# Expert weights kept raw: one load per expert, rounding moved into each slot

## The chip, the cores and the metric

The kernel runs on one core of one Trainium2 chip. The metric is the device time of one execution in microseconds (us). Five engines work side by side, each through its own instruction queue in order: PE multiplies matrices (PEld is its weight load), ACT and DVE work elementwise, POOL does small elementwise work and issues the DMAs that take their addresses from a table, SP issues most other DMAs. Semaphores order the queues among each other.

## The reference, cut to what matters

The program is a small vision tower on 64 images: patch embedding with attention, a gated attention unit, and then a mixture-of-experts layer with a shared expert, all in float32. The last layer is what the change touches:

```
logits = xf @ Wr.T                      # xf: 4096 tokens x 192
topv, idx = top_k(logits, 2)            # two of 8 experts for each token
gate_k = softmax(topv)
h   = relu(xf @ W1[e].T + b1[e])        # first layer of expert e: 192 -> 768
y   = h @ W2[e].T + b2[e]               # second layer: 768 -> 192
moe = sum over the two experts of gate * y
out = moe + 0.2 * (relu(xf @ sW1.T + sb1) @ sW2.T + sb2)    # the shared expert
```

## The kernel before, in words

**Products in parts.** A float32 product is made of rounded operands (type fp32r): hi is the value rounded, lo is the value less hi, rounded. A product x·w is hi·hi + hi·lo + lo·hi and, for the last 64 of the 192 input rows, two further matmuls on packed tiles called `both` and `rest`. So each weight block has four tiles, `hi`, `lo`, `both` and `rest` (class `Packed`), and each product is five matmuls (L139). For the weights, `hi` and `both` are rounded copies of raw slabs 0 and 1, `lo` is slab 0 less `hi`, and `rest` (97 rows) is slab 2, of which some rows are the low part and one row, a bias, is the high part.

**The stages.** The tower runs 8 groups of 512 tokens in a loop. The last group is interleaved by hand with the shared expert (function `last` on each engine), which goes over 16 halves h of 256 tokens: `hs(h)` is its first layer (30 matmuls on PE), `hs_hi_out` (ACT, L997) and `hs_lo_out` (DVE, L2011) split the result out of PSUM, `ys(h)` is its second layer (L1459, L1460), `ys_out` (DVE, L2021 and L2023) adds it to the rows of the output, which SP loads (`load_h2`) and stores (`store`). `x_hi_out` and `x_lo_out` split the input of the next half. From h = 6 on (`MIXED`) the shared expert runs alone on PE, 7.5 to 8.7 us for each half. Beside it DVE works out the routing (`pick`, L1932 writes `mask`; `rank` on PE, L1470, counts tokens for each expert), and POOL sends 64 blocks of token rows to their places in memory with addressed DMAs (L698) and then loads the second-layer weights `w2` (`load_w2`, L689).

**The experts' stage** goes over 39 slots: 32 of 256 tokens and then 7 halved ones of 128. For slot s, SP loads its rows (`load`, L559, into `x_slot`), PE turns them (`turn_x`, L1591 and L1592), ACT and DVE copy the four weight tiles of the slot's expert into `ws1` and split the turned rows (`weights_and_x`), PE multiplies (`h`: `first_product`, L1600 to L1610, then L139), ACT and DVE apply relu (L1123, L2218), and PE runs the second layer one slot behind (`y`, L1630). On PE the order is h(s), turn_x(s+1), y(s−1). DVE adds the bias (`y_out`, L2227), ACT scales by the gate (L1130), POOL adds the rows into the output with an addressed DMA (L770).

**The first-layer weights w1.** Each expert has three slabs of 128 x 768 floats in memory. `load_w1` on SP loads them with three DMAs into one of two raw buffers (`RAW_OF`); experts 0 and 1 at h = 0, the others at h = 5, 6, 7, 8, 9 and 12 (`W1_LOADS`). Before a buffer is filled again, SP waits for its last split. ACT rounds three slabs (`w1_hi_out`, L1008 to L1010) and DVE takes the low part of slab 0 (L2028) and of the rest (`rest_lo`, L1977). Experts 0 and 1 are split in `last`, expert 1 just ahead of `pick` on DVE, the others after halves 6, 7, 8, 9, 10 and 13 (`W1_SPLITS`). So in a slot all four tiles are only copied: ACT copies `hi` (L1137) and `both` (L1142), DVE copies `lo` (L2234) and `rest` (L2235). Before its first slot in the loop, PE waits for all of w2 and for the last rows of the shared expert (`shared_ready`, set by L2023).

Of the kernel before, what the change touches and what calls it, by code (L numbers as in the profile page):

```python
# [16 lines left out]
F32 = mybir.dt.float32  # L17
F32R = mybir.dt.float32r
# [6 lines left out]
P = 128  # L25
# [139 lines left out]
def tower(nc, d, scope, psum):  # L165
    def sem(name):
        return scope.enter_context(nc.semaphore(name))
# [135 lines left out]
    after_softmax = Floor(nc, softmax_at)  # L303
    w1_raw = [[after_softmax(f"w1_raw{i}", [P, HID])[:] for i in range(3)], ws1_raw]
    w1_at = after_softmax.at
    w1 = after_softmax("w1", [P, NE * 4 * HID], F32R)
    assert w1_at + 16 * HID <= att_end and w1_at + 3 * 16 * HID <= uv_end and after_softmax.at <= end_at
# [3 lines left out]

    def of_expert(e, i, n=P):

        return w1[0:n, 4 * HID * e + HID * i:4 * HID * e + HID * (i + 1)]
# [69 lines left out]
    w1_in, w1_hi, w1_lo = [sem("w1_in0"), sem("w1_in1")], sem("w1_hi"), sem("w1_lo")  # L384
# [4 lines left out]
    RAW_OF = (0, 1, 0, 1, 0, 1, 0, 0)  # L389
    EARLIER_RAW = tuple(max((i for i in range(e) if RAW_OF[i] == RAW_OF[e]), default=-1) for e in range(NE))  # L390
    W1_LOADS = (5, 6, 7, 8, 9, 12)
    W1_SPLITS = (6, 7, 8, 9, 10, 13)
# [87 lines left out]
    def _(sp):  # L480
# [96 lines left out]
        for h in range(HALVES):  # L577
            if h + 2 < HALVES:
                sp.wait_ge(x_hi, 3 * h + 3)
                sp.wait_ge(x_lo, 2 * h + 2)  # L580
                load_x3(h + 2)
            if h == 0:
                sp.wait_ge(proj_done, SUB * G)
                load_w1(0)
                load_w1(1)
            else:
                load_h2(h)
                if h < HALVES - 1:
                    store(h - 1)
            if h in W1_LOADS:  # L590
                load_w1(2 + W1_LOADS.index(h))
# [22 lines left out]
    def _(pool):  # L614
# [128 lines left out]
        pool.wait_ge(w1_hi, 3 * 6)  # L743
        pool.wait_ge(w1_lo, 2 * 6)
# [34 lines left out]
    def _(act):  # L779
# [237 lines left out]
        def last(g):  # L1017
# [57 lines left out]
            w1_hi_out(0)  # L1075
# [12 lines left out]
            w1_hi_out(1)  # L1088
            for h in range(MIXED, HALVES - 1):
                hs_hi_out(h)  # L1090
                x_hi_out(h + 1)
                if h == MIXED:
                    gate_exp(1)
                if h in W1_SPLITS:
                    w1_hi_out(2 + W1_SPLITS.index(h))
# [36 lines left out]
        def weights_and_x(s):  # L1132
# [4 lines left out]
            act.activation(ws1.hi[:], w1[:, bass.ds(4 * HID * e, HID)], ACT.Copy).then_inc(w1_by_act, 1)  # L1137
# [4 lines left out]
            act.activation(ws1.both[:], w1[:, bass.ds(4 * HID * e + HID * 2, HID)], ACT.Copy).then_inc(w1_by_act, 1)  # L1142
# [12 lines left out]
        act.wait_ge(w1_lo, 2 * NE)  # L1155
# [7 lines left out]
    def _(pe):  # L1163
# [431 lines left out]
        def first_product(s, out):  # L1595
# [5 lines left out]
            pe.wait_ge(w1_by_dve, 2 * s + 1)  # L1601
# [6 lines left out]
            pe.wait_ge(w1_by_dve, 2 * s + 2)  # L1608
# [45 lines left out]
    def _(dve):  # L1654
# [425 lines left out]
        def last(g):  # L2080
# [77 lines left out]
            w1_lo_out(0)  # L2158
# [5 lines left out]
            w1_lo_out(1)  # L2164
# [9 lines left out]
            w1_lo_out(2)  # L2174
            for h in range(MIXED + 1, HALVES - 1):
# [17 lines left out]
                if h in W1_SPLITS:  # L2193
                    w1_lo_out(2 + W1_SPLITS.index(h))
# [35 lines left out]
        def weights_and_x(s):  # L2230
# [3 lines left out]
            dve.tensor_copy(ws1.lo[:], w1[:, bass.ds(4 * HID * e + HID, HID)]).then_inc(w1_by_dve, 1)  # L2234
            dve.tensor_copy(ws1.rest[:], w1[0:REST, bass.ds(4 * HID * e + HID * 3, HID)]).then_inc(w1_by_dve, 1)  # L2235
# [16 lines left out]
        dve.wait_ge(w1_hi, 3 * NE)  # L2252
# [113 lines left out]
```

## Time and profile before

| | |
|---|---|
| median of 3 runs | 957.88 us (955.88 to 960.24) |
| the profiled execution | 951.42 us, of which its span is 949.5 us |
| PE busy in the span | 861.8 us, 91% |
| DVE, ACT, POOL busy | 584.0 us, 465.8 us, 316.4 us |
| mean granted clock of PE | 0.981 of full speed |
| shared expert alone, 560 to 633 us | PE idle 6.85 of 73 us |
| change-over to the slots, 633 to 650 us | PE idle 4.34 of 17 us |
| full slots, 650 to 903 us | PE idle 0 |

All times below are of the profiled execution, counted from the start of its span. A row of a timeline has the start, the duration, the engine, the line, the operation with its tiles, the count, and in brackets how long the engine had been idle and who ended that. The three names w1, w2 and ws1 appear in rows as `w`, `w_sb` and `ws`, since the trace leaves buffer numbers out.

### The profile page before, as it was taken

Reading aid. Unit: us, or ns where it says so; the run is one execution under the profiler, and the core shown is the slowest. Engines: PE = TensorE matmul, PEld = TensorE weight load, DVE = VectorE, ACT = ScalarE, POOL = GpSimd, SP = SyncE. Lnnn points to the kernel's source line nnn. Section 1 sums busy time; section 2 is a strip of 40 time slices with the busy share of each in tenths; the row PEclk is TensorE's granted clock in tenths of the full one; section 3 lists DMA queues with packets and bytes.
Section 4 is the critical chain, followed back from the end, with each engine's and each line's share of the span. In section 5 each row is a group of like instructions: output and inputs, shape, how many; then the busy total and the mean of one; then the engine's idle time right before and its main releaser. Section 6 shows DMA issues by size and latency. Waiting matters only on the chain. (4 is left out here: it accounts for less than half of the span.)

```text
span 949.5 us, 18572 instructions
## 1 busy us (share of the span) xinstructions
PE 861.8 (91%) x5700; PEld 792.5 (83%) x5701; DVE 584.0 (62%) x1219; ACT 465.8 (49%) x938; POOL 316.4 (33%) x401
## 2 busy tenths in 40 slices
PE   4988999989999899998879888989999999999994
PEld 3667778878888788887768888879999999999994
DVE  3667768676686867868885568954444444444341
ACT  4445464453635536455333345444555555555551
POOL 3012031131202213022135377612555544444442
PEclk9999999999999999999998989999999999999998
DMA  8610042060501407731422378752333333333321
GB/s 261 183 68 1 1 177 75 9 241 0 223 27 66 184 0 267 261 102 42 159 86 73 114 225 278 240 211 43 51 51 50 50 50 50 50 50 51 40 39 17
DMA packets 55504, 98.85 MB, mean 104 GB/s; under 512 B 10418, under 2 KB 43796, under 8 KB 53524
## 3 DMA queue, kind: packets, MB, share of 16 engines
q1 hardware_dynamic: 39220, 77.87, 25.2%
q0 software_dynamic: 14448, 18.06, 10.5%
q10 hardware_dynamic: 1792, 2.36, 0.7%
q8 instruction: 24, 0.39, 0.2%
q14 instruction: 20, 0.16, 0.0%
HBM read 72.36 MB, written 48.40 MB: 127 GB/s over the span
## 5 line engine op out<-in xcount | busy, mean ns | idle before, releaser
L1630 PE MATMUL psum<-w_sb,h_t 128*128 x852 | 145.1, 326 | 0.8 <-DVE y_slot L2227 0.8
L770 POOL DMA_INDIRECT out<-y_slot,tokens x71 | 112.7, 1587 | 83.6 <-ACT y_slot L1130 56.1
L1630 PEld LDWEIGHTS psum<-w_sb,h_t 128*128 128x128 f32 x852 | 137.5, 190 | 1.1 <-issue 1.0
L645 POOL TENSOR_TENSOR coef<-coef,minus_half 128x4 f32<-128x4 f32 x8 | 8.2, 1021 | 246.1 <-DVE coef L1749 246.1
L139 PE MATMUL psum<-xs_t_hi,ws_hi 128*128 128x256 f32 (+1 forms) x291 | 83.8, 288 | 5.6 <-DVE hs_lo L2011 3.2
L139 PE MATMUL psum<-xs_t_rest,ws_rest 97*128 97x256 f32 (+1 forms) x291 | 82.8, 284 | 0.0
L139 PE MATMUL psum<-xs_t_both,ws_both 128*128 128x256 f32 (+1 forms) x291 | 82.5, 284 | 0.0
L139 PE MATMUL psum<-xs_t_lo,ws_hi 128*128 128x256 f32 (+1 forms) x291 | 82.5, 283 | 0.0
L139 PE MATMUL psum<-xs_t_hi,ws_lo 128*128 128x256 f32 (+1 forms) x291 | 82.1, 282 | 0.0
L698 POOL DMA_INDIRECT slot_rows<-w_sb,rows x64 | 67.7, 1058 | 19.6 <-issue 17.9
L2218 DVE TENSOR_SCALAR h_t<-psum 128x512 f32<-128x512 f32 (+1 forms) x39 | 25.1, 644 | 78.6 <-PE psum L139 78.6
L1137 ACT ACTIVATE ws_hi<-w 128x768 fp32r x39 | 33.0, 847 | 76.3 <-PE psum L139 76.3
L139 PEld LDWEIGHTS psum<-xs_t_hi,ws_hi 128*128 128x128 f32 x291 | 56.3, 194 | 6.7 <-DVE hs_lo L2011 3.8
L997 ACT ACTIVATE hs_hi<-psum 128x512 fp32r<-128x512 f32 x48 | 28.5, 598 | 66.7 <-PE psum L139 65.7
L1130 ACT ACTIVATE y_slot<-y_slot,meta 128x192 f32<-128x192 f32 x71 | 32.3, 456 | 56.5 <-DVE y_slot L2227 46.1
L766 POOL CAST tokens<-meta 128x1 uint32 (+1 forms) x71 | 31.9, 450 | 81.6 <-DMA out<-y_slot,tokens 43.7
L821 ACT ACTIVATE probs<-probs 128x768 f32<-128x768 f32 x32 | 26.9, 841 | 63.2 <-DVE probs L1714 63.0
L1459 PE MATMUL psum<-ws_both,hs_hi 128*128 128x384 f32 x160 | 51.8, 379 | 6.7 <-DVE hs_lo L2011 6.6
L2227 DVE TENSOR_TENSOR y_slot<-psum,b_sb 128x192 f32<-128x192 f32 x71 | 25.4, 358 | 50.4 <-PE psum L1630 47.8
L139 PEld LDWEIGHTS psum<-xs_t_hi,ws_lo 128*128 128x128 f32 x291 | 56.2, 193 | 0.0
L139 PEld LDWEIGHTS psum<-xs_t_rest,ws_rest 97*128 97x128 f32 x291 | 56.1, 193 | 0.0
L139 PEld LDWEIGHTS psum<-xs_t_both,ws_both 128*128 128x128 f32 x291 | 56.0, 192 | 0.0
(300 smaller groups left out, 2484.5 us busy)
## 6 DMA issues: line engine op xcount, KB each, us to landing
slot_rows<-pad_rows SPq DMA_DIRECT2D x8, 3104.0 KB, 14.4
w_sb<-patches SPq DMA_DIRECT2D x7, 1536.0 KB, 6.8
x_slot<-slot_rows SPq DMA_DIRECT2D x32, 194.0 KB
w_raw<-w SPq DMA_DIRECT2D x15, 384.0 KB, 5.2
w_sb<-w POOLq DMA_DIRECT2D x8, 576.0 KB, 6.8
w_sb<-w SPq DMA_DIRECT2D x9, 384.0 KB
out_rows<-h_of_groups SPq DMA_DIRECT2D x16, 192.0 KB
out<-out_rows SPq DMA_DIRECT2D x16, 192.0 KB, 2.7
```

Of the source, the lines that this page charges most:

```text
L139: m = pe.matmul(out, stationary[i], moving[i], start=(i == 0), stop=(i == 4))
L698: pool.indirect_dma_start(out=d["slot_rows"], out_offset=bass.IndirectOffsetOnAxis(ap=rows[:, k, t:t + 1], axis=0), in_=x3_all[:, t, :], i ...
L766: pool.tensor_copy(tokens[:, j:j + 1], meta[:, bass.ds(s, 1), j, 1]).then_inc(tokens_ready, 1)
L770: pool.indirect_dma_start(out=d["out"], out_offset=bass.IndirectOffsetOnAxis(ap=tokens[:, j:j + 1], axis=0), in_=y_slot[:, j, 1, :], in_of ...
L821: act.activation(x, x, ACT.Exp).then_inc(exp_done, 1)
L997: act.activation(flat(hs_hi)[:, SLOT * 2 * b:SLOT * 2 * (b + 1)], psum[:, hs_bank(n), :], ACT.Relu).then_inc(hs_hi_ready, 1)
L1130: act.activation(y_slot[:, j, 1, :], y_slot[:, j, 0, :], ACT.Copy, scale=meta[:, bass.ds(s, 1), j, 0]).then_inc(y_ready, 1)
L1137: act.activation(ws1.hi[:], w1[:, bass.ds(4 * HID * e, HID)], ACT.Copy).then_inc(w1_by_act, 1)
L1459: pe.matmul(*first, start=(c == 0), stop=False)
L1630: m = pe.matmul(psum[:, j, 0:EMB], h_t[par][:, c, P * j:P * j + P], w2[:, bass.ds(e, 1), c, :].rearrange("p a n -> p (a n)"), start=(c == ...
L2218: dve.tensor_scalar(h_t[par][:, 2:4, 0:P * tiles(s)], h_chunks(1, s), 0.0, None, ALU.max).then_inc(h_by_dve, 1)
L2227: dve.tensor_tensor(y_slot[:, j, 0, :], psum[:, j, 0:EMB], b2[:, bass.ds(e, 1), :].rearrange("p a n -> p (a n)"), ALU.add).then_inc(y_plai ...
```

## The change

The three slabs of an expert now go with one DMA straight to their home, `w1[:, e]`, and stay raw; the two raw buffers are gone. The loads stand at h = 0 (expert 0) and h = 5 to 11. SP's waits for the split of an earlier expert are gone; it waits once ahead of experts 1 and 5, for data that lay there before. Ahead of the slots only the rest slab is worked on: ACT rounds it into a small tile (`w1_rest_hi_out`), DVE writes the mixed slab back in place (`w1_rest_out`); expert 0 where it was, the others after halves 7 to 13. In each slot ACT's two copies now round raw slabs. DVE copies `rest` first, waits for ACT's `hi`, and subtracts it from the raw slab to make `lo`. PE's `first_product` waits for both of DVE's tiles ahead of its second matmul. POOL's `load_w2` of experts 4 to 6 no longer waits for the split of six experts. PE's waits for w2 and for `shared_ready` move from ahead of slot 1 into y(0), behind h(1).

```diff
-    RAW_OF = (0, 1, 0, 1, 0, 1, 0, 0)
-    W1_LOADS = (5, 6, 7, 8, 9, 12)
-    W1_SPLITS = (6, 7, 8, 9, 10, 13)
+    W1_LOADS = (5, 6, 7, 8, 9, 10, 11)
+    W1_RESTS = (7, 8, 9, 10, 11, 12, 13)
...
         def load_w1(e):
-            if EARLIER_RAW[e] >= 0:
-                sp.wait_ge(w1_hi, 3 * EARLIER_RAW[e] + 3)
-                sp.wait_ge(w1_lo, 2 * EARLIER_RAW[e] + 2)
-            raw = w1_raw[RAW_OF[e]]
-            for i in range(3):
-                sp.dma_start(raw[i], d["w1"][e, :, i, :]).then_inc(w1_in[RAW_OF[e]], 16)
+            if e == 1:
+                sp.wait_ge(uv_done, 9 * G)
+                sp.wait_ge(h1_plus_act, SUB * G)
+            if e == 5:
+                sp.wait_ge(route_done, 2 * G)
+                sp.wait_ge(x3_t_kept, 32 * G)
+                sp.wait_ge(x3_kept, 16 * G)
+                sp.wait_ge(h2_kept, 16 * G)
+            sp.dma_start(w1[:, e], d["w1"][e]).then_inc(w1_in[e], 16)
...
-        pool.wait_ge(w1_hi, 3 * 6)
-        pool.wait_ge(w1_lo, 2 * 6)
+        pool.wait_ge(shared_lo, 2)
         load_w2(range(4, NE - 1))
...
+        def w1_rest_hi_out(e):
+            act.wait_ge(w1_in[e], 16)
+            least(act, w1_rest_ready, e)
+            act.activation(w1_rest_hi[:], w1[0:REST, e, 2], ACT.Copy).then_inc(w1_rest_rounded, 1)
...
+        def w1_rest_out(e):
+            dve.wait_ge(w1_rest_rounded, e + 1)
+            dve.scalar_tensor_tensor(w1[0:REST, e, 2], w1_rest_hi[:].bitcast(F32), not_bias_hi[0:REST], w1[0:REST, e, 2], ALU.mult, ALU.add)\
+               .then_inc(w1_rest_ready, 1)
...
-            pe.wait_ge(w1_by_dve, 2 * s + 1)
+            pe.wait_ge(w1_by_dve, 2 * s + 2)
             pe.matmul(out, weights[1], x[1], start=False, stop=False)
...
         def y(s, par, e):
+            if isinstance(s, int) and s == 0:
+                pe.wait_ge(w2_in, 16 * NE)
+                pe.wait_ge(shared_ready, HS * HALVES)
...
-        pe.wait_ge(w2_in, 16 * NE)
         pe.wait_ge(table_ready, 1)
-        pe.wait_ge(shared_ready, HS * HALVES)
         slots(pe, step)
...
-            w1_lo_out(1)
             pick(1, 0)
...
             ys_out(6)
-            w1_lo_out(2)
...
-            dve.tensor_copy(ws1.lo[:], w1[:, bass.ds(4 * HID * e + HID, HID)]).then_inc(w1_by_dve, 1)
-            dve.tensor_copy(ws1.rest[:], w1[0:REST, bass.ds(4 * HID * e + HID * 3, HID)]).then_inc(w1_by_dve, 1)
+            dve.tensor_copy(ws1.rest[:], w1[0:REST, bass.ds(e, 1), 2].rearrange("p a n -> p (a n)")).then_inc(w1_by_dve, 1)
+            dve.wait_ge(w1_by_act, 2 * s + 1)
+            dve.tensor_tensor(ws1.lo[:], w1[:, bass.ds(e, 1), 0].rearrange("p a n -> p (a n)"), ws1.hi[:].bitcast(F32), ALU.subtract).then_inc(w1_by_dve, 1)
```

## Rows read from the trace of the kernel before

**Rows 1.** The page's first part: busy us, share of the span, instructions.

```profile
PE 861.8 (91%) x5700; PEld 792.5 (83%) x5701; DVE 584.0 (62%) x1219; ACT 465.8 (49%) x938; POOL 316.4 (33%) x401
```

**Rows 2.** Windows of two stages: length, busy of each engine, PEclk, DMA share, GB/s.

```profile
560.00:633.00 73.00, 66.15 (x478) 63.92 (x478) 60.02 (x144) 35.09 (x67) 44.17 (x47) 0.98 0.80 260
...
650.00:903.00 253.00, 253.00 (x1858) 253.00 (x1858) 105.97 (x225) 138.33 (x288) 123.88 (x157) 1.00 0.34 49
```

**Rows 3.** Timeline of PE, where it had been idle, 560 to 650 us.

```profile
560.30 0.43 PE L1470 MATMUL psum<-mask,consts_sb 128*128 128x64 f32 x2 [2.10 <-DVE mask L1932]
571.39 0.41 PE L1459 MATMUL psum<-ws_both,hs_hi 128*128 128x384 f32 x1 [1.56 <-DVE hs_lo L2011]
580.05 0.44 PE L1459 MATMUL psum<-ws_both,hs_hi 128*128 128x384 f32 x1 [0.29 <-DVE hs_lo L2011]
587.61 0.41 PE L1459 MATMUL psum<-ws_both,hs_hi 128*128 128x384 f32 x1 [1.42 <-DVE hs_lo L2011]
...
634.56 0.30 PE L1591 MATMUL psum<-consts_sb,x_slot 128*128 128x128 f32 x1 [1.98 <-DMA x_slot<-slot_rows]
...
647.58 0.35 PE L1600 MATMUL psum<-xs_t_hi,ws_hi 128*128 128x256 f32 x1 [1.92 <-issue]
```

**Rows 4.** Timeline of DVE around the splits of experts 1 and 2.

```profile
555.32 0.95 DVE L2028 TENSOR_TENSOR w<-w_sb,w 128x768 fp32r<-128x768 f32 x1
556.19 1.01 DVE L1977 SCALAR_TENSOR_TENSOR w<-w,consts_sb,w_sb 97x768 fp32r<-97x768 f32 x1
...
570.56 1.88 DVE L2011 SCALAR_TENSOR_TENSOR hs_lo<-psum,hs_hi 128x512 fp32r<-128x512 f32 x3
```

**Rows 5.** Timeline of ACT after half 7: a rounding, and the next half.

```profile
571.28 0.83 ACT L1008 ACTIVATE w<-w_sb 128x768 fp32r<-128x768 f32 x1
...
576.36 0.60 ACT L997 ACTIVATE hs_hi<-psum 128x512 fp32r<-128x512 f32 x1 [2.77 <-PE psum L139]
```

**Rows 6.** Window of PE after the wait for mask: PE busy, PEclk, DMA.

```profile
562.00:564.00 2.00, 2.00 (x9) 0.50 0.99 393
```

**Rows 7.** POOL and SP ahead of the first slot; a window of all engines.

```profile
618.35 1.59 POOL L689 DMA_DIRECT2D w_sb<-w  x3 [4.42 <-DMA slot_rows<-w_sb,rows]
...
623.41 0.40 SPq L544 DMA_DIRECT2D out<-out_rows  x1
630.29 0.33 SPq L540 DMA_DIRECT2D out_rows<-h_of_groups  x1
631.88 1.95 SPq L559 DMA_DIRECT2D x_slot<-slot_rows  x2
...
624.00:626.00 2.00, 2.00 (x19) 2.00 (x18) 2.00 (x4) 1.10 (x2) 0.00 (x0) 1.00 1.03 397
```

**Rows 8.** SP's load of slot 2, and PE's use of it.

```profile
648.22 0.39 SPq L559 DMA_DIRECT2D x_slot<-slot_rows  x1
...
651.25 0.27 PE L1591 MATMUL psum<-consts_sb,x_slot 128*128 128x128 f32 x1
```

**Rows 9.** Timeline of ACT, DVE and PEld in a halved slot.

```profile
904.01 0.84 ACT L1137 ACTIVATE ws_hi<-w 128x768 fp32r x1 [1.88 <-PE psum L139]
904.52 0.57 DVE L2235 CAST ws_rest<-w 97x768 fp32r x1
905.36 0.29 DVE L2237 TENSOR_TENSOR xs_t_lo<-psum,xs_t_hi 128x128 fp32r<-128x128 f32 x1 [0.28 <-ACT xs_t_rest L1141]
905.69 0.28 DVE L2238 TENSOR_TENSOR xs_t_both<-psum,xs_t_both 64x128 fp32r<-64x128 f32 x1
...
906.14 0.19 PEld L1607 LDWEIGHTS psum<-xs_t_both,ws_both 128*128 128x128 f32 x1
```

**Rows 10.** The same in a full slot: DVE's last split, PE's use.

```profile
740.81 0.42 DVE L2238 TENSOR_TENSOR xs_t_both<-psum,xs_t_both 64x256 fp32r<-64x256 f32 x1
...
742.97 0.19 PEld L1607 LDWEIGHTS psum<-xs_t_both,ws_both 128*128 128x128 f32 x1
```

**Rows 11.** POOL's line L753: duration ns, least, median and most, then starts.

```profile
L753 POOL COPY meta<-x_slot x39: 186/962/1202, 634.6 to 931.6; 128x4 f32 x24, 128x4 f32<-128x4 f32 x8, 128x2 f32<-128x2 f32 x7
```

More of the change, by code:

```diff
@@ L302, in tower @@
     assert after_scores.at <= softmax_at
[L303 to L307, printed above, removed]
+    h_t_end = softmax_at + 4 * HK * SLOT
+    w1_at = h_t_end
+    w1_room = Floor(nc, w1_at)
+    w1 = w1_room("w1", [P, NE, 3, HID])
+    w1_rest_hi = w1_room("w1_rest_hi", [REST, HID], F32R)
+    w1_bytes = 12 * HID
+    assert w1_at >= softmax_at + 4 * HK * SLOT and w1_at + w1_bytes <= att_end and w1_at + 5 * w1_bytes <= uv_end and w1_room.at <= end_at
     RANKS = 4
     PARTS = ((0, BT // 2), (BT // 2, BT), (BT, NT))
-    def of_expert(e, i, n=P):
-        return w1[0:n, 4 * HID * e + HID * i:4 * HID * e + HID * (i + 1)]
     def hs_bank(n):
@@ L383, in tower @@
     x_turned, x_t_hi, x_t_lo = sem("x_turned"), sem("x_t_hi"), sem("x_t_lo")
-    w1_in, w1_hi, w1_lo = [sem("w1_in0"), sem("w1_in1")], sem("w1_hi"), sem("w1_lo")
+    w1_in, w1_rest_rounded, w1_rest_ready = [sem(f"w1_in{e}") for e in range(NE)], sem("w1_rest_rounded"), sem("w1_rest_ready")
     w1_by_act, w1_by_dve = sem("w1_by_act"), sem("w1_by_dve")
@@ L584, in _ @@
                 load_w1(0)
-                load_w1(1)
             else:
@@ L590, in _ @@
             if h in W1_LOADS:
-                load_w1(2 + W1_LOADS.index(h))
+                load_w1(1 + W1_LOADS.index(h))
         for (a, b), part in zip(PARTS, sent):
@@ L1074, in last @@
             x_hi_out(4)
-            w1_hi_out(0)
+            w1_rest_hi_out(0)
             hs_hi_out(4)
@@ L1087, in last @@
             x_hi_out(6)
-            w1_hi_out(1)
             for h in range(MIXED, HALVES - 1):
@@ L1093, in last @@
                     gate_exp(1)
-                if h in W1_SPLITS:
-                    w1_hi_out(2 + W1_SPLITS.index(h))
+                if h in W1_RESTS:
+                    w1_rest_hi_out(1 + W1_RESTS.index(h))
         act.wait_ge(patch_weights_in, 32)
@@ L1136, in weights_and_x @@
             least(act, h_done, HK // 2 * s)
-            act.activation(ws1.hi[:], w1[:, bass.ds(4 * HID * e, HID)], ACT.Copy).then_inc(w1_by_act, 1)
+            act.activation(ws1.hi[:], w1[:, bass.ds(e, 1), 0].rearrange("p a n -> p (a n)"), ACT.Copy).then_inc(w1_by_act, 1)
             act.wait_ge(x_turned, s + 1)
@@ L1141, in weights_and_x @@
                 act.activation(part, psum[0:TAIL, RANKS, SLOT:SLOT + w], ACT.Copy).then_inc(x_t_hi, 1)
-            act.activation(ws1.both[:], w1[:, bass.ds(4 * HID * e + HID * 2, HID)], ACT.Copy).then_inc(w1_by_act, 1)
+            act.activation(ws1.both[:], w1[:, bass.ds(e, 1), 1].rearrange("p a n -> p (a n)"), ACT.Copy).then_inc(w1_by_act, 1)
         def step(s, par, half):
@@ L1154, in _ @@
         hs_hi_out(HALVES - 1)
-        act.wait_ge(w1_lo, 2 * NE)
+        act.wait_ge(w1_rest_ready, NE)
         h_out(0, 0, 0)
@@ L2157, in last @@
             moments2(g, 16 * g + 8)
-            w1_lo_out(0)
+            w1_rest_out(0)
             ys_out(4)
@@ L2192, in last @@
                     shared_bias_to_experts()
-                if h in W1_SPLITS:
-                    w1_lo_out(2 + W1_SPLITS.index(h))
+                if h in W1_RESTS:
+                    w1_rest_out(1 + W1_RESTS.index(h))
         dve.wait_ge(w_conv_rounded, 1)
@@ L2251, in _ @@
         hs_lo_out(HALVES - 1)
-        dve.wait_ge(w1_hi, 3 * NE)
         h_out(0, 0)
```

19 lines of the change are left out of this document (removed).

## The prediction

> **What bounds the kernel now.** I read the page first, for the busy shares: PE is busy 91% of the span, DVE 62%, ACT 49% [rows 1]. So the end is set by PE, and a change of ACT's or DVE's work counts only where PE waits for it. The windows by stage say where that is: in the full slots PE is never idle, 253.00 of 253.00 us, and while the shared expert runs alone it is idle 6.85 of 73 us [rows 2]. Then the timeline of PE with the idle time ahead of each instruction: it waits 2.10 us for DVE's mask, 1.56 and 1.42 us for DVE's hs_lo (another 1.41 us at 596.27 is the same case as the 1.42), 0.29 us in a half without trouble, 1.98 us for the rows of the first slot, and 1.92 us ahead of slot 1 [rows 3]. The timeline of DVE says why: ahead of the mask it splits expert 1, and the long ones of the other waits follow a split too [rows 4].
>
> **What the splits cost now.** On DVE a split is 0.95 us (low part of slab 0) and 1.01 us (rest); since neighbours overlap by 0.08 it takes 0.87 + 0.93 = 1.80 us of the queue [rows 4]. On ACT it is three roundings of 0.83 us, of which the change leaves one ahead of the slots; but ACT then waits 2.77 us for PE in the next half [rows 5], so ACT's two roundings fewer for each expert, 13 us in all, are worth nothing: PE's own work hides them. DVE's part is on the path where it stands ahead of what PE wants.
>
> **Gain in the shared expert.** (1) The split of expert 1 leaves its place ahead of `pick`, whole. DVE ran without a gap from it to the mask, so the mask comes 1.80 us sooner, and PE's wait of 2.10 falls to 0.30. (2) The split after half 6 goes too, and DVE had no gap from the mask to there either. So hs_lo of half 7, which began at 570.56 [rows 4], can begin 3.6 us sooner, while PE gets there 571.39 − 1.56 − 1.80 = 568.0: the wait of 1.56 goes whole. Together PE begins ys(7) 3.3 us sooner. (3) After halves 8 and 9 the split shrinks to its rest part; DVE gains 0.87 us at each, and the waits of 1.42 and 1.41 shrink by as much. (4) The other splits, of halves 7 and 10 to 13, stand where PE waits no more than its usual 0.3 us: nothing. Sum 3.3 + 2 x 0.87 = 5.0 us.
>
> After the wait for the mask the granted clock was at 0.50, the lower level of 1.2 GHz, in 562 to 564 us [rows 6]. It had been idle for 2.10 us before it fell. If the shorter wait keeps it at 2.4 GHz, half of these 2 us at least is saved, but DVE's chain, 3.6 us sooner against the 3.3 above, lets PE use only some 0.3 us of that; I count none.
>
> **What happens to these 5.0 us.** They must pass the wait for the first slot's rows, and there the next late thing is DMA. SP stores the rows of half 13 at 623.41 and may load half 15 into the same buffer only when they have landed, at 630.29; 1.6 us later it issues the load of slot 0, at 631.88, and PE goes on at 634.56, 2.7 us after that [rows 7]. The store took 6.5 us because the DMA engines were full: share 1.03, 397 GB/s, with POOL's w2 loads that could begin at 618.35, after the last addressed DMA had landed [rows 7]. Bounds: if the store lands in 2.7 us, as slot 0's rows do, the wait for it shrinks by 6.5 − 2.7 = 3.8, slot 0's rows come at 634.56 − 5.0 − 3.8, before PE (627.6) wants them, and the gain here is 5.0 + 1.98 = 7.0 us. If the DMA stream keeps its time, it is nothing. Between: the loads of w1 are the same bytes. Expert 1's moves from h = 0 to h = 5, those of experts 2 to 6 one half down, which the halves' own gain about makes up for, and the last from h = 12 up to 11, which is some 13 us sooner: out of the full stretch, and into a stage whose mean share is 0.80 [rows 2]. One load of 1.18 MB is 3.0 us at 397 GB/s. So the addressed DMAs land and the w2 loads start about 3 us sooner, and the store, issued 5.0 us sooner, waits a little longer behind them: I take slot 0's rows 4.1 us sooner, and PE's wait there 2.9 instead of 1.98.
>
> POOL's new wait for `shared_lo` frees nothing: it was held by the addressed DMAs (4.42 us of idle time at 618.35, released by them [rows 7]). SP's waits for splits go too; nobody waited for what stood behind them.
>
> **PE's waits moved into y(0).** Ahead of slot 1 PE waits 1.92 us [rows 3], of which the end is the start-up of the slot loop. Now h(1) follows ys(15) at once, and y(0) comes long after w2 and the rows are there. But behind h(1) comes the turn of slot 2, and its rows hang on SP: it stores half 15 when DVE has finished it, as before, and issues the load of slot 2 at 648.22. With 2.7 us to land that is 650.9, and PE wants it at 651.25 [rows 8]. So of 1.92 us only 0.3 remains a gain; the wait moves to turn_x(2). Bounds 0 and 1.9.
>
> **Cost in the slots.** ACT's two copies round instead of copying: 0.84 before, 0.83 for a rounding of the same size [rows 5, 9]. On DVE the copy of `lo` (0.57, as for `rest`) becomes a subtraction, 0.95 by its row of the same shape, and it waits for ACT's `hi`; behind it in DVE's queue stand the two splits of x, for which PE's third and fourth matmul wait. In a halved slot: `hi` ends 904.01 + 0.84 = 904.85, the subtraction runs to 905.83, x_lo starts at 905.75 instead of 905.36, and its partner ends 0.39 later, 905.97 + 0.39 = 906.36; with 0.05 for the signal 906.41, where PE loads that weight at 906.14 [rows 9]. So 0.27 us of waiting in each of the slots 34 to 38, which follow a halved y: 1.4 us. In a full slot the last split ends at 741.23 and PE wants it at 742.97 [rows 10]: 1.7 us to spare, for a delay of some 0.1 us (there, too, the subtraction ends just behind the point where x_lo began), so 33 slots cost nothing. Without that spare each would cost its delay.
>
> The meta copies on POOL take 0.19 us at best and 0.96 in the median [rows 11], and in the slots they start beside DVE's weight copies. If that is what stretches them, the subtraction, 0.38 us longer than the copy, stretches them by up to as much again, and the load of a later slot, which waits for them, goes out later; I count nothing, since the copies now stand apart with a gap between them, and keep the 0.38 for the slower rival. The Trainium skill (SBUF — State Buffer, section "SBUF: two separate sides") says that DVE and GpSimd share a pair of ports as an exclusive lock, which DVE takes for a fast copy and for an operation with two SBUF inputs too; the spread from 0.19 to 0.96 agrees with it.
>
> **Sum.** −4.1 − 0.3 + 1.4 = −3.0 us on the profiled execution, 951.42 to 948.4. That execution stands 6.5 us (0.7%) below the median of the runs, 957.88; with the same difference the median comes to 954.9.
>
> **Rivals.**
> *The DMA stream drains in time* (faster). The store lands fast, slot 0's rows are there when PE comes: −7.0 − 0.3 + 1.4 = −5.9, 952.0. For it: a whole w1 load leaves the full stretch and POOL's DMAs meet fewer splits. Against: the w2 loads still end as one block just ahead of the store.
> *The gain is hidden anyway* (no change). Slot 0's rows land when they did, PE waits 7.0 us for them instead of 1.98: 0 − 0.3 + 1.4 = +1.1, 959.0. For it: the share of 1.03 ahead of that point; the stretch 560 to 633 has only 0.20 x 73 = 14.6 us of engine time free and takes in one w1 load more.
> *The loads collide* (slower). The w1 loads of halves 10 and 11 now stand among the addressed DMAs, ahead of SP's loads of x. If they push the last addressed DMA, and with it w2, the store and slot 0, back by one load, 3.0 us, and the stretched meta copies cost 0.38 us in each of five halved slots: +3.0 + 1.9 − 0.3 + 1.4 = +6.0, 963.9; without the meta copies +4.1, 962.0. It decides from the point where the last addressed DMA lands later than 618.35. By the Trainium skill (DMA: Bandwidth & Descriptors, section "Queues, rings and completion order") each DMA engine consumes one queue's descriptors in order, so an x load behind a w1 load waits for all of it, 3.0 us by the row above. No row here shows PE waiting for such an x, though halves 7 to 9 had such loads before.
> *A full slot stalls*: it takes a delay beyond 1.7 us, seventeen times the 0.1 worked out; I give it no chance of its own.
>
> **How the numbers follow.** Chances: forecast 0.48, stream drains 0.22, hidden 0.18, collision 0.12. A measurement of this kernel tells 0.5%, 4.8 us, from no change. Faster by more: nearly all of the first rival (0.20) and the forecast's upper end, where the store lands 2 us sooner than I take it (0.07), 0.27. Slower by more: most of the collision, 0.09. Between: 0.64. The range: from 950.5 (the first rival less 1.5, since the runs themselves spread 2 us to each side) to 961.0, which takes in the hidden case with the same spread and stops short of the collision. The forecast's own range is 952 to 958.
>
> **What would show it.** The mask's wait falls to some 0.3 us and that ahead of ys(7) goes; those at halves 9 and 10 are near 0.5; if they stay, steps 1 to 3 are wrong. The wait at the first slot's turn is 2 to 4 us, under 0.5 if the stream drains, near 7 if it is hidden; the addressed DMAs then end at 615, or 618 and later. The wait of 1.92 appears at turn_x(2) as 1.6 us. In halved slots PE waits about 0.3 us at L1607, in full slots not at all. I am wrong altogether if PE waits in full slots, or if x or h2 loads come late in halves 9 to 13.

## The result, and the profile after

The changed kernel was measured twice. Beside the first 20 runs of the kernel before (median 957.0 us) its median of 20 runs was 951.7 us, ratio 0.9951 with a 95% interval of 0.9934 to 0.9967. On another occasion (experiment 9) it was 952.03 against 954.51 us, ratio 0.9977 (0.9952 to 1.0003). Forecast was 954.9. Its profiled execution took 948.98 us, span 947.2; that of before 951.42, span 949.5.

The page of the changed kernel, engines' busy time and share of the span (answers to [rows 1]):

```profile
span 947.2 us, 18517 instructions
...
PE 864.3 (91%) x5700; PEld 794.3 (84%) x5701; DVE 592.9 (63%) x1211; ACT 454.8 (48%) x922; POOL 309.4 (33%) x401
```

PE is as busy as before. ACT has 11 us less to do (13 were worked out), and nothing shows that this gains anything by itself: none of PE's waits below is released by ACT but the first, which was there before. The windows answer to [rows 2] (columns as there):

```profile
648.00:901.00 253.00, 253.00 (x1856) 253.00 (x1856) 117.28 (x223) 138.62 (x289) 119.24 (x158) 1.00 0.33 49
...
560.00:630.00 70.00, 62.75 (x465) 60.37 (x464) 54.86 (x135) 27.69 (x56) 42.70 (x48) 0.99 0.86 283
```

In the full slots PE is still never idle, with DVE's busy time up from 106 to 117 us. While the shared expert runs alone, PE is idle 70.00 − 62.75 = 7.25 us. Where, the timeline of PE says (start, duration, instruction, idle time before it and its releaser); it answers to [rows 3]:

```profile
540.91 0.66 PE L1306 MATMUL psum<-consts_sb,x 128*128 128x128 f32 x4 [2.24 <-ACT x L871]
...
557.49 0.43 PE L1458 MATMUL psum<-mask,consts_sb 128*128 128x64 f32 x2
...
566.80 0.41 PE L1447 MATMUL psum<-ws_both,hs_hi 128*128 128x384 f32 x1 [1.37 <-DVE hs_lo L1999]
...
582.07 0.41 PE L1447 MATMUL psum<-ws_both,hs_hi 128*128 128x384 f32 x1 [0.47 <-DVE hs_lo L1999]
...
589.85 0.41 PE L1447 MATMUL psum<-ws_both,hs_hi 128*128 128x384 f32 x1 [0.54 <-DVE hs_lo L1999]
...
621.21 0.44 PE L1447 MATMUL psum<-ws_both,hs_hi 128*128 128x384 f32 x1 [0.29 <-DVE hs_lo L1999]
...
629.66 0.45 PE L1579 MATMUL psum<-consts_sb,x_slot 128*128 128x128 f32 x1 [3.49 <-DMA x_slot<-slot_rows]
...
647.34 0.33 PE L1579 MATMUL psum<-consts_sb,x_slot 128*128 128x128 f32 x1 [1.43 <-DMA x_slot<-slot_rows]
```

The row at 557.49 is the rank product (PE counting tokens for each expert) that waited 2.10 us for the mask: no wait is left. At 566.80 (ys of half 7) 1.37 us remain, at 582.07 and 589.85 some 0.5. At 629.66 the wait for the first slot's rows has grown from 1.98 to 3.49 us, and a new one of 1.43 stands at slot 2. The clock after the longer wait is in the windows of 2 us behind it (PEclk is third from the right: granted clock, DMA share, GB/s):

```profile
628.00:630.00 2.00, 0.34 (x2) 0.33 (x3) 0.96 (x1) 0.00 (x0) 0.19 (x1) 0.77 0.44 139
630.00:632.00 2.00, 2.00 (x10) 1.96 (x9) 0.27 (x1) 1.21 (x4) 0.19 (x1) 0.50 0.00 0
632.00:634.00 2.00, 2.00 (x10) 2.00 (x9) 1.30 (x5) 0.45 (x2) 0.00 (x0) 0.50 0.00 0
634.00:636.00 2.00, 2.00 (x11) 2.00 (x11) 1.97 (x5) 1.56 (x3) 0.00 (x0) 0.52 0.15 49
```

0.50 is the lower level of 1.2 GHz. What it costs shows in PE's busy time from the first slot's turn to slot 2's: 16.25 us, against 13.90 before, where the clock is 1.00 and the work the same, so 2.35 us. Before, the clock was 1.00 behind its wait of 1.98 at this place, and fell behind the mask instead [rows 6].

**A ruler that the first half doesn't disturb.** The first 541 us differ by up to 10 us between the executions traced here. So from here on each kernel is measured from one instruction, the turn of x at 541.08 us in the trace of before and 540.91 after: to the first slot's turn, to slot 2's turn, from there to the end, and in all. Of the change only two things lie ahead of it, the load of expert 1 that is no longer there and the smaller split of expert 0 (ACT at 521 us, DVE at 537 in the kernel before), and PE's wait at this point is 2.18 us before and 2.24 after. In the kernel before that row is

```profile
541.08 1.11 PE L1318 MATMUL psum<-consts_sb,x 128*128 128x128 f32 x4 [2.18 <-ACT x L874]
```

The first four columns are us of one traced execution; medians are of 12 runs where not said.

| kernel | to first slot | to slot 2 | slots 2 to end | turn of x to end | median us | ratio to before (95%) |
|---|---|---|---|---|---|---|
| before | 93.48 | 110.17 | 298.25 | 408.4 | | |
| after | 88.75 | 106.43 | 299.86 | 406.3 | 951.70 (20) | 0.9951 (0.9934 to 0.9967) |
| 9: after, again | 88.61 | 105.55 | 299.96 | 405.5 | 952.03 | 0.9977 (0.9952 to 1.0003) |
| 1: rows first | 86.83 | 103.37 | 299.85 | 403.2 | 949.21 | 0.9940 (0.9916 to 0.9964) |
| 2: slot 2 first | 89.09 | 105.17 | 299.75 | 404.9 | 951.58 | 0.9953 (0.9927 to 0.9979) |
| 3: both | 87.68 | 102.21 | 299.81 | 402.0 | 948.26 (11) | 0.9939 (0.9916 to 0.9962) |
| 12: both, again | 87.60 | 102.16 | 299.72 | 401.9 | 950.15 | 0.9952 (0.9926 to 0.9979) |
| 4: no subtraction | 89.81 | 106.49 | 298.59 | 405.1 | 951.69 | 0.9976 (0.9954 to 0.9998) |
| 5: splits put back | 91.98 | 108.92 | 299.79 | 408.7 | 957.00 | 1.0009 (0.9988 to 1.0030) |
| 6: both, splits put back | 92.15 | 108.02 | 299.83 | 407.9 | 952.70 | 0.9981 (0.9957 to 1.0006) |
| 7: both, w2 after rows | 85.75 | 103.10 | 299.98 | 403.1 | 950.36 (6) | 0.9950 (0.9931 to 0.9970) |
| 8: waits back | 88.89 | 106.31 | 299.74 | 406.1 | 953.89 | 0.9989 (0.9967 to 1.0012) |
| 10: before, both | 91.62 | 110.98 | 298.07 | 409.1 | 954.89 | 0.9998 (0.9972 to 1.0023) |
| 11: last w1 in half 12 | 89.58 | 107.15 | 299.90 | 407.1 | 950.70 | 0.9953 (0.9924 to 0.9982) |

The column of the slots repeats within 0.3 us over eleven executions with the change's slots. The ratios don't rank what lies within 3 us; the ruler does better, though each line is one execution: its whole stretch repeats within 0.1 us for both moves and 0.8 for the changed kernel. By it the change is worth 2.1 and 2.9 us, against a single trace of before. The clock right behind the turn of x is at 0.50 before (542 to 544 us) and 0.51 in the second trace of after (544 to 546), at 1.00 in the first, so the 2.9 compares the more alike.

### The profile page after: what moved, and what is told of

It is laid out like the page before. It is cut to its first block and busy times, and to the rows that moved or that the text cites. A ratio compares the mean times of both kernels' runs of the same rounds, so it can differ in the third digit from the quotient of the medians.

```text
span 947.2 us, 18517 instructions
## 1 busy us (share of the span) xinstructions
PE 864.3 (91%) x5700; PEld 794.3 (84%) x5701; DVE 592.9 (63%) x1211; ACT 454.8 (48%) x922; POOL 309.4 (33%) x401
## 5 line engine op out<-in xcount | busy, mean ns | idle before, releaser
L139 PEld LDWEIGHTS psum<-xs_t_lo,ws_hi 128*128 128x128 f32 x291 | 55.9, 192 | 0.0
```

Of the source, the lines that this page charges most:

```text
L139: m = pe.matmul(out, stationary[i], moving[i], start=(i == 0), stop=(i == 4))
```

## The experiments

**1. Rows first.** SP issues the loads of slots 0 and 1 ahead of the load of h2 for half 15, which waits until half 13's rows are stored.

```diff
+                if h == HALVES - 1:
+                    (the waits for sent and table_ready)
+                    load(0, 0)
+                    load(1, 1)
                 load_h2(h)
...
-        load(0, 0)
-        load(1, 1)
```

> The changed kernel, with SP's loads of slots 0 and 1 moved ahead of the load of h2 for half 15. Theory (SP stands waiting for half 13's rows to be stored, 617.01 to 622.52 in the changed kernel, while everything that the load of slot 0 needs has been there since 618.9): the load goes out at about 620.5, lands by 626 at the latest, and PE, which wants the rows at 626.17, waits under 0.5 us instead of 3.49. The half-clock stretch that follows this wait (granted clock 0.50 to 0.52 from 630 to 636) goes as well, which is worth 2.5 us. The profiled execution falls by 5 to 6 us, from 948.98 to about 943.5, and the ratio to the kernel before is about 0.990. Rival (the DMA engines are full, share 1.02, so the rows' packets only come out when the w2 loads are through at about 628): the wait stays at 2 us or more, the half clock too, and the time falls by less than 1.5 us. Second rival (the rows come, but the later load of h2 for half 15 makes DVE late for ys of half 15): the wait moves there, 1 to 3 us of the gain stay.

SP's timeline after the change shows the hold: the store of half 13 is issued at 617.01, and SP stands until the load at 622.52.

```profile
617.01 0.39 SPq L540 DMA_DIRECT2D out<-out_rows  x1
622.52 0.33 SPq L536 DMA_DIRECT2D out_rows<-h_of_groups  x1
624.09 1.61 SPq L558 DMA_DIRECT2D x_slot<-slot_rows  x2
```

In the experiment the load goes out at 620.78, and PE waits 0.91 us:

```profile
620.78 1.58 SPq L558 DMA_DIRECT2D x_slot<-slot_rows  x2
```
```profile
628.31 0.30 PE L1580 MATMUL psum<-consts_sb,x_slot 128*128 128x128 f32 x1 [0.91 <-DMA x_slot<-slot_rows]
```

```profile
628.00:630.00 2.00, 1.69 (x13) 1.73 (x14) 1.26 (x2) 1.68 (x5) 0.19 (x1) 1.00 0.87 321
```

The clock stays at 1.00, here and in the windows up to 636, and the DMA engines are still at 0.87. The stretch fell by 3.1 us against the first trace of after and 2.3 against the second, where 5 to 6 were expected: the mechanism holds, the size doesn't. Counted from the turn of x, the issue came 3.9 us sooner (79.30 against 83.18), the rows only 1.9 (86.83 against 88.75). Issued sooner, they took 7.5 us instead of 5.6. So the rival, full DMA engines, holds half of it. The clock that was kept was expected to give 2.5 us; from the first slot's turn to slot 2's PE takes 16.54 us, against 17.68 and 16.94, so it gives 1.1 and 0.4.

**2. Slot 2 first.** The load of slot 2 goes ahead of the store of half 15, that of slot 3 out of the loop.

```diff
         store(HALVES - 2)
+        (the waits for x_turned 1 and meta_ready 1)
+        load(2, 0)
         store(HALVES - 1)
```

> The changed kernel, with SP's load of slot 2 moved ahead of the store of half 15, and with it the load of slot 3 out of the loop. Theory (the wait of 1.43 us at the turn of slot 2 hangs on this store, for which SP waits until DVE has finished half 15): the wait goes whole, the time falls by 1.4 us to about 947.5, ratio about 0.9936. Rival (the wait is the landing of the load and the start of SP's loop, not the store): the wait stays, the time does not change, ratio 0.9951.

No wait is left at slot 2's turn. From the first slot's turn to that of slot 2 PE takes 16.08 us, against 17.68 and 16.94; to the end 1.4 and 0.6 us less. The wait did hang on the store.

**3 and 12. Both, twice.**

> Both moves of SP's loads together. Theory: the two add up, 6 to 7.4 us below the changed kernel, about 942, ratio 0.988 to 0.989, with PE waiting under 0.5 us for any slot's rows up to slot 3. Rival (one limit behind both, the DMA engines): no more than 1.5 us. If the moved load of h2 for half 15 is late, PE or DVE waits in half 15 instead and 3 us or less are gained.

> The changed kernel with both moves of SP's loads once more, beside the changed kernel on the same chip. Theory: 3 to 4.3 us below it, ratio to the kernel before 0.992 to 0.994, the stretch from the turn of x to the end 402 to 403 us. Rival (the lower time of the first run was its clock): within 1 us of the changed kernel.

402.0 and 401.9 us: 3.5 to 4.4 below the two traces of after, as expected the second time and short of the first expectation. The ratios, 0.9939 and 0.9952, fell short both times (0.988 to 0.989, then 0.992 to 0.994 were expected). PE still waits 1.54 us (1.13 in the second) for the first slot:

```profile
630.96 0.30 PE L1586 MATMUL psum<-consts_sb,x_slot 128*128 128x128 f32 x1 [1.54 <-DMA x_slot<-slot_rows]
```

This kernel is the shortest by the ruler, some 6.5 us under the kernel before. By medians it stands below the changed kernel both times (948.26 and 950.15 against 951.70 and 952.03), but the intervals overlap.

**4. No subtraction.** A plain copy of the raw slab, which leaves the low part of it out of the product; DVE's wait for ACT's rounding goes with it.

```diff
-            dve.wait_ge(w1_by_act, 2 * s + 1)
-            dve.tensor_tensor(ws1.lo[:], w1[:, bass.ds(e, 1), 0]..., ws1.hi[:].bitcast(F32), ALU.subtract)
+            dve.tensor_copy(ws1.lo[:], w1[:, bass.ds(e, 1), 0]...)
```

> The changed kernel with a plain copy of the raw slab in place of the subtraction in each slot, and without DVE's wait for ACT's rounding: the low part of the first slab is left out of the product. Theory (the subtraction costs only where y is short, in the halved slots, some 0.3 us in each of four or five): the time falls by 1.2 to 1.5 us, ratio about 0.9937, and the window of full slots, in which PE is never idle, keeps its length. Rival (the longer operation on DVE also holds up the copies of meta on POOL and with them the loads of later slots, all along): more than 2.5 us, ratio under 0.9925. Second rival (the cost lies elsewhere, at the start of the slots): no change, ratio 0.995.

From slot 2 to the end it takes 298.59 us against 299.72 to 299.98, some 1.3 us less, which the medians don't resolve (951.69 against 951.70 and 952.03); in neither is PE idle in the full slots. In a halved slot of the changed kernel the five matmuls of `first_product` and DVE's operations stand so:

```profile
901.14 0.96 DVE L2221 TENSOR_TENSOR ws_lo<-w,ws_hi 128x768 fp32r<-128x768 f32 x1 [0.38 <-ACT ws_hi L1125]
...
901.93 0.36 PE L1588 MATMUL psum<-xs_t_hi,ws_hi 128*128 128x128 f32 x1
902.02 0.28 DVE L2223 TENSOR_TENSOR xs_t_lo<-psum,xs_t_hi 128x128 fp32r<-128x128 f32 x1
...
902.15 0.33 PE L1590 MATMUL psum<-xs_t_hi,ws_lo 128*128 128x128 f32 x1
902.33 0.28 DVE L2224 TENSOR_TENSOR xs_t_both<-psum,xs_t_both 64x128 fp32r<-64x128 f32 x1
...
902.36 0.33 PE L1592 MATMUL psum<-xs_t_lo,ws_hi 128*128 128x128 f32 x1
...
902.76 0.30 PE L1595 MATMUL psum<-xs_t_both,ws_both 128*128 128x128 f32 x1
...
902.90 0.28 PE L1597 MATMUL psum<-xs_t_rest,ws_rest 97*128 97x128 f32 x1
```

Without the subtraction:

```profile
904.19 0.36 PE L1588 MATMUL psum<-xs_t_hi,ws_hi 128*128 128x128 f32 x1
...
904.72 0.27 PE L1597 MATMUL psum<-xs_t_rest,ws_rest 97*128 97x128 f32 x1
```

From the first to the fifth it is 0.97 us against 0.53: the second waits for the subtraction, the third and the fourth for x_lo and its partner, which stand behind it. This is the forecast's place, at 0.44 us instead of 0.27 for each such slot. Five of them would be 2.2 us; only 1.3 come back, since without the subtraction three of these slots still follow each other at 5.8 us, where the kernel before has 5.5. What holds them is not shown.

**5. Splits put back.** Dummy operations of the same size as two old splits, ahead of `pick` and behind the rows of half 6.

```diff
             ys_out(5)
+            split_put_back(0)    # 128x768 subtraction, 97x768 two-input operation
             pick(1, 0)
...
             ys_out(6)
+            split_put_back(1)
```

> The changed kernel, with DVE's work of two old splits put back as dummy operations on data that nobody reads (a subtraction of 128x768 and a two-input operation of 97x768, once ahead of pick and once after the rows of half 6). Theory (steps 1 and 2 give PE 3.3 us or more, but the first slot's rows then take most of it back): the mask's wait is 2.1 us again and that ahead of ys of half 7 is 1.4 or more, a half-clock stretch follows the mask, PE reaches the first slot 3.3 to 4.3 us later than in the changed kernel, counted from the same point at 541 us; the wait there falls from 3.49 to 2 us or less, and the half-clock stretch after it, worth 2.5 us, goes. At the end -1 to +2 us against the changed kernel. Rival (what PE gains reaches the end): +3.3 us or more at the end. Second rival (the two splits were hidden behind PE's own work): no wait comes back, 0.

```profile
561.80 0.44 PE L1461 MATMUL psum<-mask,consts_sb 128*128 128x64 f32 x2 [2.11 <-DVE mask L1923]
...
572.89 0.41 PE L1450 MATMUL psum<-ws_both,hs_hi 128*128 128x384 f32 x1 [1.56 <-DVE hs_lo L2002]
...
634.57 0.44 PE L1582 MATMUL psum<-consts_sb,x_slot 128*128 128x128 f32 x1 [2.27 <-DMA x_slot<-slot_rows]
```

The waits of 2.11 and 1.56 us are those of before [rows 3], and the first slot comes 3.2 and 3.4 us later than in the two traces of after. At the end it is 2.4 and 3.2 us, and the ratio is 1.0009. So the theory was too pessimistic: of the 4.4 and 3.8 us by which ys of half 7 comes later, 2.4 and 3.2 reach the end, and these two splits are worth as much as the whole change. The first slot's rows don't stand at a fixed time; they follow half 13, and so DVE and PE.

**6. Both, and the splits put back.**

> The kernel with both moves of SP's loads, with the same dummy operations. Theory (there the first slot's rows hold back only 1.54 us): the 3.3 to 4.3 us reach the end but for up to 1.5, so the stretch from 541 us to the end is 2 to 3 us longer than with both moves alone. Rival (as in the changed kernel, nothing of it reaches the end): within 1 us.

407.9 against 402.0, and 952.70 us in the median against 948.26 and 950.15. More than expected reaches the end: 4.5 us at the first slot already, with a wait of 3.17 us ahead of ys of half 7 and the clock at 0.50 from 560 to 566. The rival, that nothing of it reaches the end, is excluded.

**7. w2 after the rows.** On top of both moves, POOL issues w2 for experts 4 to 7 only when the rows of slots 0 and 1 have landed.

```diff
         pool.wait_ge(shared_lo, 2)
+        pool.wait_ge(x_slot_in[0], 16)
+        pool.wait_ge(x_slot_in[1], 16)
         load_w2(range(4, NE - 1))
```

> Both moves of SP's loads, and POOL's loads of w2 for experts 4 to 7 wait until the rows of slots 0 and 1 have landed. Theory (the 1.54 us that are left at the first slot are the rows' 8 us behind w2 in full DMA engines, share 1.02 to 1.05; alone they land in under 4 us): the wait of 1.54 goes; w2 is late by 4 us or so, which costs nothing, since PE asks for it only in y of slot 0, 18 us later. The stretch from 541 us to the end is 1.0 to 1.6 us shorter than with both moves alone, the time about 946.7 in the median. Rival (the rows' descriptors themselves are slow): the wait stays, no gain. Second rival (w2 becomes late for y of slot 0): 1 us or more slower.

The wait goes, and the first slot starts 1.9 us sooner (85.75). From issue to landing a load of rows takes 3.1 us, where it was 8.8 with both moves alone (8.6 in the second): the w2 stream is what lengthened it. But by slot 2 it is 0.9 us later than with both moves alone. Behind the first slot's turn PE waits 0.39, 0.16 and 0.87 us for DVE, and its clock falls:

```profile
636.00:638.00 2.00, 1.13 (x8) 0.92 (x7) 1.97 (x5) 0.78 (x2) 0.00 (x0) 0.89 0.56 211
638.00:640.00 2.00, 2.00 (x11) 2.00 (x11) 0.90 (x2) 0.00 (x0) 0.00 (x0) 0.50 0.43 114
640.00:642.00 2.00, 2.00 (x15) 2.00 (x14) 0.62 (x2) 0.54 (x1) 0.00 (x0) 0.76 0.04 8
```

PE is busy all through the slow stretch, so 2 x (0.11 + 0.50 + 0.24) = 1.7 us are lost there. Neither rival said so.

**8. Waits back.** PE's waits for w2 and the shared rows again ahead of slot 1.

> The changed kernel, with PE's waits for w2 and for the shared rows back ahead of slot 1. Theory (step 7: what is gained by the moved waits is mostly given back at the turn of slot 2, whose rows hang on SP's store of half 15): the wait of 1.9 us ahead of slot 1 is back, that of 1.43 at the turn of slot 2 goes, and the end is 0.3 to 0.6 us later. Rival (moving the waits gave 2 us that stay): the end is 2 us later. Second rival (w2 itself is late): more than 2 us.

```profile
634.04 0.45 PE L1579 MATMUL psum<-consts_sb,x_slot 128*128 128x128 f32 x1 [2.95 <-DMA x_slot<-slot_rows]
...
647.78 0.35 PE L1588 MATMUL psum<-xs_t_hi,ws_hi 128*128 128x256 f32 x1 [1.91 <-issue]
```

The wait of 1.91 is back and that at slot 2 gone; from the first slot to slot 2 PE takes 17.42 us, between the 16.94 and 17.68 of after. So moving the waits gave within 0.5 us of nothing; the prediction said 0.3.

**9. After, again.**

> The changed kernel itself once more, so that it stands beside the following three on the same chip. Theory (at an equal granted clock the change is worth 2.1 us, as the stretch from 541 us to the end says, 406.3 against 408.4; what the first comparison gives beyond that comes from the clock of its executions): ratio 0.995 to 0.998, the stretch from the turn of x at 541 us to the end within 1 us of 406.3. Rival (the change is worth the 4.7 us of the first comparison at any clock): ratio 0.995 again, with the same mean clock as the kernel before.

```profile
560.31 0.44 PE L1458 MATMUL psum<-mask,consts_sb 128*128 128x64 f32 x2 [0.32 <-DVE mask L1920]
...
569.46 0.41 PE L1447 MATMUL psum<-ws_both,hs_hi 128*128 128x384 f32 x1 [1.21 <-DVE hs_lo L1999]
...
631.60 0.45 PE L1579 MATMUL psum<-consts_sb,x_slot 128*128 128x128 f32 x1 [2.77 <-DMA x_slot<-slot_rows]
...
648.54 0.33 PE L1579 MATMUL psum<-consts_sb,x_slot 128*128 128x128 f32 x1 [1.54 <-DMA x_slot<-slot_rows]
```

405.5 us, within 1 us of 406.3, and ratio 0.9977. Its wait for the first slot is 2.77 us, and the clock falls for a shorter time behind it (0.82, 0.50 and 0.82 in the windows from 630 to 636): PE is busy 15.11 us up to slot 2's turn, 1.2 more than before and not 2.35. A straight line for time against the mean granted clock of each execution, with one slope and a level for each kernel, fitted by least squares to the runs whose clock is on record (97 of before, 32 of the changed kernel), gives 0.76 us for 0.001 of clock. At a clock of 0.978 it puts the kernel before at 953.1 ± 0.3, the changed one at 951.0 ± 0.5 and both moves at 948.3 ± 0.5. So 2.1 us at equal clock, as the theory had it, and not the rival's 4.7. The mean clocks are 0.9753 and 0.9768, which adds 1.1 us; whether the change raised the clock or the runs fell so is not shown. The first comparison's 4.7 us (3.2 to 6.3) are more than that; the clock of the runs of before in it is not known, so what makes up the rest stays open.

**10. Before, with both moves.**

> The kernel before the change, with both moves of SP's loads and nothing else. Theory (the kernel before loses only its 1.98 us to the first slot's rows): the wait of 1.98 goes, that of 1.92 ahead of slot 1 stays, the stretch from the turn of x to the end falls by 1.7 to 2.3 us from 408.4, ratio 0.998. With both moves the change is then worth some 4 us in this stretch (402.0 of the changed kernel with both moves against 406.4) where it was worth 2.1 without them. Rival (SP's order is worth as much before the change as after it, 4.3 us): 404.

The rows are there in time, the first slot starts 1.9 us sooner, and all of it is lost before slot 2 (110.98 against 110.17). PE now waits 2.01 us ahead of slot 1, and there the clock falls, which it didn't before:

```profile
632.77 0.27 PE L1598 MATMUL psum<-consts_sb,x_slot 128*128 128x128 f32 x1
...
647.03 0.55 PE L1607 MATMUL psum<-xs_t_hi,ws_hi 128*128 128x256 f32 x1 [2.01 <-issue]
```
```profile
646.00:648.00 2.00, 0.97 (x4) 1.00 (x5) 0.00 (x0) 0.00 (x0) 0.01 (x1) 0.73 0.30 98
648.00:650.00 2.00, 2.00 (x12) 2.00 (x11) 0.00 (x0) 0.47 (x1) 0.18 (x1) 0.50 0.40 99
650.00:652.00 2.00, 2.00 (x17) 2.00 (x17) 0.69 (x1) 0.13 (x1) 0.00 (x0) 0.92 0.00 0
```

Theory and rival both missed. This is one trace: by the straight line of experiment 9 its 12 runs stand at 952.1 ± 0.8, against 953.1 ± 0.3 for the kernel before, so a gain of 1 us is not excluded, but the 3.5 to 4.4 of the changed kernel are. That the moves pay where PE doesn't stop ahead of slot 1, that is, together with PE's moved waits, is the likely reason; no run has the change, both moves and this stop.

**11. The last w1 load in half 12.**

```diff
-    W1_LOADS = (5, 6, 7, 8, 9, 10, 11)
+    W1_LOADS = (5, 6, 7, 8, 9, 10, 12)
```

> The changed kernel, with the load of the last expert's w1 issued in half 12, as in the kernel before, instead of half 11. Theory of the prediction (one w1 load less in the full stretch lets w2, half 13's store and the first slot's rows come up to 3 us sooner): the wait for the first slot's rows grows from 3.49 to 5 or 6.5 us and the end comes 1.5 to 3 us later. Rival (these rows follow DVE and the store of half 13, not the amount of bytes): the wait stays within 0.7 us of 3.49, the end within 0.7 us.

```profile
631.13 0.45 PE L1579 MATMUL psum<-consts_sb,x_slot 128*128 128x128 f32 x1 [3.69 <-DMA x_slot<-slot_rows]
```

3.69 against 3.49 and 2.77; the end 0.8 and 1.5 us later, the median 1 us lower. The first slot's rows come at 89.58, within the 88.61 to 89.81 of the runs whose edit lies behind them, and the last w2 loads start sooner than in the changed kernel, not later (74.28 us behind the turn of x, against 77.99 and 76.56). The prediction's reason for the rows, one load less in the full stretch worth 3 us, isn't borne out; nor is the rival's 0.7 us kept at the end.

## Why the prediction was right, and where it was not

**Steps 1 and 2** said 0.30 us at the mask, and the second trace of after has 0.32. They said that the wait at ys of half 7 goes whole; 1.37 and 1.21 us remain. What failed is the time at which PE gets there: it was worked out with the half clock that followed the mask [rows 6], and the clock stayed at 1.00. So PE comes sooner and waits for DVE. Since DVE is what is late there, the gain follows DVE: 26.47 us from the turn of x in the second trace, 25.89 in the first, against 30.31, so 3.8 and 4.4 where 3.3 were forecast. Experiment 5 takes all of it back (30.30).

**Step 3** said waits near 0.5: they are 0.47 and 0.54. At 621.21 PE has gained 6.2 us (5.7 in the second trace), with 5.0 forecast.

**The first slot's rows** (the part on what happens to the 5.0 us, step 5 in the order of the sum) were to come 4.1 us sooner, with PE waiting 2.9. They came 4.7 and 4.9 us sooner, and PE waits 3.49 and 2.77. The size is near, by luck: the reason is not the one given. It had w2 start 3 us sooner. POOL's row says otherwise:

```profile
618.90 2.12 POOL L687 DMA_DIRECT2D w_sb<-w  x4 [2.66 <-DMA slot_rows<-w_sb,rows]
```

That is 77.99 us behind the turn of x (76.56 in the second trace), and 77.27 before [rows 7]; experiment 11 says the same of the w1 load that was to bring it. What moves is the store of half 13. It goes out 6.2 us sooner, with the halves, and SP goes on 5.5 us later instead of 6.9; slot 0's load then takes 5.6 us instead of 2.7. In the second trace the store goes out 5.7 us sooner, and the two take 7.1 and 3.2 us:

```profile
619.67 0.40 SPq L540 DMA_DIRECT2D out<-out_rows  x1
626.78 0.33 SPq L536 DMA_DIRECT2D out_rows<-h_of_groups  x1
628.38 1.61 SPq L558 DMA_DIRECT2D x_slot<-slot_rows  x2
```

So which of the two pays varies. From the store to PE's use of the rows it is 12.65 and 11.93 us, against 11.15 before: of the 6.2 and 5.7 us, 1.5 and 0.8 are lost beside the w2 loads. The Trainium skill (DMA: Bandwidth & Descriptors, section "Queues, rings and completion order") says that each engine takes turns between the queues that have work, a packet at a time. The runs agree: the rows, on SP's queue, were used at 628.31 in experiment 1, with w2 on POOL's queue and the engines busy at 0.87 up to 630: 7.4 us from issue to landing, against 3.1 without w2 (experiment 7), but not behind all that was under way. The three rivals fall by the same rows: the wait is neither gone (the stream drains) nor 7 us (hidden), and no addressed DMA is late by a load (collision).

**The clock after the first slot's wait** is the term that the sum lacked. The prediction counted none, on the one place where it looked, the mask. It moved: no loss behind the mask, 2.35 or 1.2 us of PE's time behind the first slot's turn. Not all of this reaches slot 2, since a faster PE waits for DVE there: experiment 2, with the same fall and no wait left at slot 2, takes 16.08 us from turn to turn, experiment 3, with the clock at 1.00, 14.53, and that is 1.55 us. At this place it fell behind each wait of 2.27 to 3.69 us in these traces, and behind none of 1.98, 1.54, 1.13 and 0.91.

**PE's waits moved into y(0)** (step 7 in the expectations): 1.6 us at slot 2's turn was forecast; it is 1.43 and 1.54, for the reason given (experiment 2). **Step 4** and ACT's part hold: at the other halves PE waits 0.30 us or less, and nowhere behind the turn of x for ACT.

**The slots**: 1.6 and 1.7 us lost, 1.4 forecast. Experiment 4 gives 1.3 to the subtraction. It is 0.44 us a slot rather than 0.27, since the second and third matmul wait too, less what the wait of 0.46 for rows in a halved slot of before gives back. The stretched copies of meta didn't come. Their rows (count, then shortest, median and longest in ns), first before, then after, then with plain copies only:

```profile
L753 POOL COPY meta<-x_slot x37: 770/987/1202, 659.6 to 931.6; 128x4 f32 x24, 128x2 f32<-128x2 f32 x7, 128x4 f32<-128x4 f32 x6
```
```profile
L750 POOL COPY meta<-x_slot x37: 762/770/1607, 655.6 to 929.1; 128x4 f32 x24, 128x2 f32<-128x2 f32 x7, 128x4 f32<-128x4 f32 x6
```
```profile
L750 POOL COPY meta<-x_slot x37: 201/1184/1402, 657.8 to 930.8; 128x4 f32 x24, 128x2 f32<-128x2 f32 x7, 128x4 f32<-128x4 f32 x6
```

The median fell from 987 to 770 ns. The Trainium skill (SBUF — State Buffer, section "SBUF: two separate sides") gives DVE's fast copies and its operations with two SBUF inputs the same lock on the ports shared with GpSimd. The runs agree only in that the copies take far more than their shortest 0.2 us beside either: the two don't stand alike here, as two copies of DVE in a row go with 1184 ns, and a copy and a subtraction with a pause between them with 770.

**Sum**: −3.0 forecast, −2.1 and −2.9 by the ruler. Term by term: the first slot's rows −4.7 and −4.9 (forecast −4.1), from there to slot 2 +1.0 and +0.25 (−0.3), the slots +1.6 and +1.7 (+1.4). That the total is so near is luck in part: the rows' gain is larger than forecast by 0.6 and 0.8 us, and the clock, which the sum lacked, takes that back. The profiled execution, 948.98, is 0.6 us from the 948.4 worked out. The predicted median, 954.9, is 3.2 us above the measured one, because 6.5 us were added for the distance of a median from a profiled execution, which is 2.7 here. The 6.5 came from three runs, whose clock is not on record.

## What to carry to other kernels

Take work out of the engine that the bottleneck waits for, and the gain goes as far as the next transfer that is issued behind someone else's wait: here two moves of SP's loads gave 3.5 to 4.4 us by the ruler (2.7 ± 0.7 at equal clock) on top of the change's own 2.1 to 2.9. Measure a small change from an instruction just ahead of its first effect, since what lies before moves the whole time by more, up to 10 us here. A wait costs its length and, where the clock falls behind it, more: here 1.2 to 2.35 us of PE's time behind waits of 0.87 to 3.49 us, of which a part is hidden when PE would have waited for another engine anyway.

## What was not expected of the hardware

A load issued 3.9 us sooner, into a full DMA stretch, was used 1.9 us sooner, after 7.5 us; in the kernel before, with a DMA share of 0.27 to 0.44, it took 2.7. Loss of clock moved from wait to wait as waits were shortened: in the one trace of each, taking a wait of 1.54 us away (experiment 7) and taking one of 1.98 away (experiment 10) was followed by a stretch at 0.50 some 7 to 14 us later, worth 1.7 us in each, behind waits of 0.87 and 2.01 us whose like (0.87 in experiment 3, 1.92 before) had cost only themselves. In experiments 6 and 10 PE has nearly the same three waits as in experiment 7 (0.38, 0.16, 0.87 and 0.42, 0.15, 0.87), and the clock stays at 1.00 behind them. Why it falls in the one and not in the others stays open.
